# A decoder block on one core: where the MLP's bias product stands, where its second group is normed, and how many buffers hold the normed rows

## What was changed

The loads and the buffer of b1 move from the weights that are loaded in the second layer to those loaded in the first. The bias product and its add stand at the start of the second layer. Group 1's norm, centring, transposes and splits stand among the operations of pairs B and Z, and the normed rows of odd groups have buffers of their own (the split query weights of the cross attention, which are free by then). The split of w2 into high parts stands in two pieces at other places.

```diff
@@ HiddenWeights, MlpWeights
+        self.bias = sb("bias_hidden", [P, FF // P], F32)
-                      (self.lns[:], columns(ln3_s)), (self.lnb[:], columns(ln3_b))]
+                      (self.lns[:], columns(ln3_s)), (self.lnb[:], columns(ln3_b)), (self.bias[:], columns(b1))]
-        self.bias1 = sb("bias_hidden", [P, FF // P], F32)
@@ layer1
-    m_hh, m_hl = SELF.hh[:, 0], SELF.hl[:, 0]
+    m_hh, m_hl = (SELF.hh[:, 0], wcq_hi[:]), (SELF.hl[:, 0], wcq_lo[:])
@@ gpsimd
         shift(CROSS, Z)
+        mlp_rstd(1)
         residual(CROSS, Z)
         for h, t, q in mlp_rest():
-            if q == 0:
-                mlp_rstd(1)
@@ scalar
         def mlp_high(n):
             if n == 0:
                 act.wait_ge(SELF.done["v"], NP)
+            if n == 1:
+                act.wait_ge(CROSS.done["q"], NP)
             act.wait_ge(s_mt, n + 1)
-            wait(act, s_h, 4 * n)
-            nc.scalar.copy(m_hh.rearrange("p k t -> p (k t)"), T).then_inc(s_mhh, 1)
+            wait(act, s_h, 4 * (n - 1))
+            nc.scalar.copy(m_hh[n % 2].rearrange("p k t -> p (k t)"), T).then_inc(s_mhh, 1)
...
             exp(CROSS, B, j)
+        act.wait_ge(w_mlp.loaded, 16 * len(w_mlp.loads))
+        high_half(0)
         p_copy(CROSS, B, 0)
...
         p_copy(CROSS, Z, 1)
-        act.wait_ge(w_mlp.loaded, 16 * len(w_mlp.loads))
-        for raw, hi, _, scale in w_mlp.pieces:
-            split_high(nc, raw, hi, scale).then_inc(w_mlp.high, 1)
+        mlp_high(1)
+        high_half(1)
         y_high(CROSS, Z)
         hidden(0)
-        mlp_high(1)
@@ vector
+            if p == 1 and not o.cross:
+                dve.wait_ge(w_mlp.multiplied, 1)
+                nc.vector.tensor_tensor(bias_h[:], w_mlp.product, bias_h[:], ALU.add).then_inc(s_mbf, 1)
...
-        dve.wait_ge(w_mlp.multiplied, 1)
-        nc.vector.tensor_tensor(bias_h[:], w_mlp.product, bias_h[:], ALU.add).then_inc(s_mbf, 1)
         normalise(CROSS, B)
+        mlp_norm(1)
         y_low(CROSS, B)
+        mlp_centre(1)
         add_out(CROSS, B)
         normalise(CROSS, Z)
+        mlp_low(1)
         y_low(CROSS, Z)
         low_half(0)
-        mlp_norm(1)
-        mlp_centre(1)
-        gelu_low(0, 0)
-        gelu_low(0, 1)
         low_half(1)
-        gelu_low(0, 2)
-        gelu_low(0, 3)
+        for k in range(4):
+            gelu_low(0, k)
         add_out(CROSS, Z)
-        mlp_low(1)
@@ tensor
         def after(i):
             if i == -1:
+                pe.wait_ge(s_mbf, 1)
                 pe.wait_ge(s_lo, 2)
...
+        bias_product()
         for i in range(FIRST, LAST + 1):
...
         scores(CROSS, Z)
-        bias_product()
         pe.wait_ge(CROSS.done["masked"], 2 * NP)
...
         weigh(CROSS, Z)
+        mlp_transposes(1)
 
         hidden_part(0, 0)
         transpose_y(CROSS, Z)
...
         out_product(CROSS)
-        mlp_transposes(1)
```

More of the change, by code:

```diff
@@ L802, with __init__ @@
 class HiddenWeights:
-    def __init__(self, sb, sem, ln3_s, ln3_b, w1):
+    def __init__(self, sb, sem, ln3_s, ln3_b, w1, b1):
         self.raw = sb("w1_raw", [P, G, FF], F32)
@@ L828, with __init__ @@
 class MlpWeights:
-    def __init__(self, sb, sem, psum, b1, w2, b2):
+    def __init__(self, sb, sem, psum, w2, b2):
         self.w2_raw = sb("w2_raw", [P, FF // P, D], F32)
@@ L839, in __init__ @@
         self.multiplied = sem("bias1_product")
-        self.loads = [(self.w2_raw[:], w2.rearrange("(k p) n -> p k n", p=P)), (self.bias1[:], columns(b1)),
+        self.loads = [(self.w2_raw[:], w2.rearrange("(k p) n -> p k n", p=P)),
                       (self.bias2[:], b2.partition_broadcast(P))]
@@ L911, in layer1 @@
     NG, GT, M = NP // 2, 2 * TOK, FF // P
-    w1_hi, w1_lo, w2_hi, w2_lo, bias_h, bias_m = (w_hid.hi, w_hid.lo, w_mlp.w2_hi, w_mlp.w2_lo, w_mlp.bias1,
+    w1_hi, w1_lo, w2_hi, w2_lo, bias_h, bias_m = (w_hid.hi, w_hid.lo, w_mlp.w2_hi, w_mlp.w2_lo, w_hid.bias,
                                                   w_mlp.bias2)
@@ L1268, in hidden, with high_half @@
                     nc.scalar.copy(gh(n, m - 1), gf[:, m - 1:m + 1]).then_inc(s_gh, 1)
+        def high_half(n):
+            raw, hi, _, scale = w_mlp.pieces[n]
+            split_high(nc, raw, hi, scale).then_inc(w_mlp.high, 1)
         def mlp_high(n):
@@ L1487, in mlp_low @@
             dve.wait_ge(s_mhh, n + 1)
-            wait(dve, s_h, 4 * n)
-            nc.vector.tensor_tensor(m_hl.rearrange("p k t -> p (k t)"), T,
-                                    m_hh.rearrange("p k t -> p (k t)").bitcast(F32), ALU.subtract).then_inc(s_mhl, 1)
+            wait(dve, s_h, 4 * (n - 1))
+            nc.vector.tensor_tensor(m_hl[n % 2].rearrange("p k t -> p (k t)"), T,
+                                    m_hh[n % 2].rearrange("p k t -> p (k t)").bitcast(F32), ALU.subtract).then_inc(s_mhl, 1)
         def low_half(n):
@@ L1577, in _, with bias_product @@
         pe.wait_ge(s_const, 7)
+        def bias_product():
+            pe.wait_ge(w_hid.loaded, 16 * len(w_hid.loads))
+            for m in range(M):
+                for kt in range(G):
+                    last = mm(w_mlp.product[:, m:m + 1], w_hid.raw[:, kt, m * P:(m + 1) * P], w_hid.lnb[:, kt:kt + 1],
+                              start=(kt == 0), stop=(kt == G - 1))
+            last.then_inc(w_mlp.multiplied, 1)
         def after(i):
             if i == -1:
+                pe.wait_ge(s_mbf, 1)
                 pe.wait_ge(s_lo, 2)
@@ L1795, in half @@
                 scores(a, f2)
[L1797 to L1804, removed]
         def hidden_part(n, k):
@@ L1814, in hidden_part @@
                     hi, lo = w1_hi[:, kt, m * P:(m + 1) * P], w1_lo[:, kt, m * P:(m + 1) * P]
-                    mm(o, hi, m_hh[:, kt], start=(kt == 0), stop=False)
-                    mm(o, lo, m_hh[:, kt], start=False, stop=False)
-                    last = mm(o, hi, m_hl[:, kt], start=False, stop=(kt == G - 1))
+                    mm(o, hi, m_hh[n % 2][:, kt], start=(kt == 0), stop=False)
+                    mm(o, lo, m_hh[n % 2][:, kt], start=False, stop=False)
+                    last = mm(o, hi, m_hl[n % 2][:, kt], start=False, stop=(kt == G - 1))
             last.then_inc(s_h, 1)
@@ L1927, in decoder @@
                 lambda *args: enter(raw, nc.sbuf_tensor, *args), lambda name: enter(kept, nc.semaphore, name),
-                ln3_s, ln3_b, w1)
+                ln3_s, ln3_b, w1, b1)
             phase(layer0, x, ctx_2048, L0_gamma, L0_beta, L0_Wq, L0_bq, L0_Wkv, L0_bkv, L0_Wo, L0_bo, x1, w_att, w_hid)
@@ L1932, in decoder @@
                     lambda *args: enter(both, nc.sbuf_tensor, *args), lambda name: enter(kept, nc.semaphore, name),
-                    psum, b1, w2, b2)
+                    psum, w2, b2)
                 phase(layer1, ctx_2048, mask_Bx1xSxS2_ff1, w_att, w_hid, w_mlp, x1, out)
```

## What the kernel has to compute

```python
x = hidden + attention(layernorm(hidden, ln1_s, ln1_b) @ w_qkv + b_qkv) @ w_ao + b_ao
x = x + cross_attention(layernorm(x, ln2_s, ln2_b), encoder) @ w_co + b_co
ln_out = layernorm(x, ln3_s, ln3_b)
return x + gelu(ln_out @ w1 + b1) @ w2 + b2          # w1 256 x 1024, w2 1024 x 256
```

## The kernel as it stood

| what | value |
|---|---|
| median of 3 runs | 839.98 us |
| the profiled execution | 840.24 us |
| its span in the trace | 838.3 us |
| mean granted TensorE clock | 0.963 |
| TensorE busy | 773.7 us (92%) |
| VectorE busy | 551.7 us (66%) |
| ScalarE busy | 480.3 us (57%) |
| GpSimd busy | 366.1 us (44%) |

### Profiler output for the unedited kernel

The page is one execution under the profiler, slowest core; times in us unless marked ns, Lnnn a source line. Parts: engine busy times, 40 slices in busy tenths (PEclk is TensorE's granted clock), DMA queues, the critical chain, the costliest instruction groups (busy, mean ns, idle before and its releaser), DMA issues. The chain is left out here.

```text
span 838.3 us, 28385 instructions
## 1 busy us (share of the span) xinstructions
PE 773.7 (92%) x11300; PEld 672.5 (80%) x11300; DVE 551.7 (66%) x1173; ACT 480.3 (57%) x955; POOL 366.1 (44%) x503
## 2 busy tenths in 40 slices
PE   4899999999999999999995479999999988989997
PEld 3588888888888888888885368888888877889997
DVE  2677777777777777767744357878777766365552
ACT  2355655555655555555553247778787775465442
POOL 3133344323442333433324238888787875412111
PEclk9999999999999999999996689999999998689999
DMA  7311100111101111010002000000000000000001
GB/s 195 91 35 35 35 15 22 34 34 34 30 7 34 34 34 34 9 28 10 10 9 72 14 1 16 18 4 18 16 18 4 18 4 4 3 1 26 27 13 39
DMA packets 31748, 22.73 MB, mean 27 GB/s; under 512 B 13776, under 2 KB 30800, under 8 KB 31632
## 3 DMA queue, kind: packets, MB, share of 16 engines
q1 hardware_dynamic: 28992, 20.51, 8.7%
q10 hardware_dynamic: 2640, 0.53, 0.3%
HBM read 18.67 MB, written 2.10 MB: 25 GB/s over the span
## 5 line engine op out<-in xcount | busy, mean ns | idle before, releaser
L418 DVE TENSOR_REDUCE nmax<-banks 128x4 f32<-128x1024 f32 x128 | 156.5, 1223 | 63.3 <-PE banks L538 63.2
L331 ACT ACTIVATE pt<-banks 128x1024 f32<-128x1024 f32 x128 | 131.1, 1024 | 112.2 <-PE banks L579 112.2
L595 PE MATMUL banks<-vw,pt 128*64 128x65 f32 x4096 | 147.6, 225 | 0.0
L595 PEld LDWEIGHTS banks<-vw,pt 128*64 128x64 f32 x4096 | 129.8, 138 | 17.2 <-ACT pt L331 0.2
L573 PE MATMUL banks<-qh,ch 64*128 64x256 f32 x512 | 91.6, 329 | 0.5 <-ACT pt L331 0.2
L573 PEld LDWEIGHTS banks<-qh,ch 64*128 64x128 f32 x512 | 53.8, 185 | 33.7 <-issue 30.6
L579 PE MATMUL banks<-nm,first_row 64*128 64x256 f32 x512 | 78.7, 279 | 0.0
L577 PE MATMUL banks<-ql,ch 64*128 64x256 f32 x512 | 78.5, 279 | 0.0
L575 PE MATMUL banks<-qh,cl 64*128 64x256 f32 x512 | 78.4, 278 | 0.0
L317 ACT ACTIVATE qh<-banks,qbias 128x512 fp32r<-128x512 f32 x64 | 44.0, 688 | 58.8 <-PE banks L526 58.8
L231 POOL TENSOR_TENSOR rstd<-veps,neghalf 128x2 f32<-128x2 f32 x16 | 11.3, 703 | 151.7 <-DVE veps L402 151.7
(11 more groups left out here) (273 smaller groups left out, 2173.9 us busy)
## 6 DMA issues: line engine op xcount, KB each, us to landing
xd<-in_x SPq DMA_DIRECT2D x32, 128.0 KB, 2.8
cd<-in_ctx SPq DMA_DIRECT2D x32, 128.0 KB, 2.8
w_raw<-in_L_xattn_w SPq DMA_DIRECT2D x2, 1024.0 KB, 5.6
xp<-in_x SPq DMA_DIRECT2D x16, 128.0 KB, 2.1
ctx_tokens<-in_ctx SPq DMA_DIRECT2D x16, 128.0 KB, 2.2
out<-self_pT SPq DMA_DIRECT2D x8, 256.0 KB, 2.1
nm<-nmaxt SPq DMA_DIRECT2D x64, 4.0 KB
w_qkv_raw<-in_L_xattn_w_qkv SPq DMA_DIRECT2D x1, 768.0 KB, 4.9
```

What stands on the lines that cost most here:

```text
L331: nc.scalar.activation(pt[:, slot:slot + 2].rearrange("p e t q -> p e (t q)"), T, ACT.Exp).then_inc(s_exp, 1)
L418: nc.vector.tensor_reduce(out=nmax[:, n, :, j], in_=M.rearrange("p e (t k) -> p e t k", t=QT), op=ALU.max, axis=AX.X, negate=True).then_in ...
L595: last = mm(Y[d % 2][half * 64:half * 64 + 64, at:at + C0 + 1], pt[:, d % 2 * 2 + e, kt, queries:queries + 64], vw[:, p.par, n, kt, 2 * j ...
```

## A guess before measuring

The prediction took the chain of waits through TensorE's order of instructions, with one open hole, as the bound. 839.98 - 3.4 - 4.4 = 832.2 us, less perhaps 0.5 us for the half clock, gave 831.7 us, range 828.5 to 835 us.

## Timing with the edit

Run time went down by 1.1%.

The changed kernel takes 830.29 us (median of 5 runs, 828.08 to 834.58), against 840.52 us before (5 runs, 839.95 to 841.8). The medians differ by 10.2 us. The ratio, formed from the single runs of both kernels, is 0.9888, with a 95% interval of 0.9854 to 0.9922: about 9.4 us, or 1.1%, faster. The interval is wide because single runs spread: the changed kernel's over 6.5 us, and those of the kernel before, in the later comparisons, from 837.46 to 842.63 us.

A forecast was written before the change was run, and what follows sets the result against it.

The forecast's parts named there:

- The direct wait: After the last cross scores: without the bias product, pair B's transposes start at about 717.1 instead of 720.5, saving 3.4 us.
- The clock: Between 720 and 734 us: the half clock may lift earlier without the one-column matmuls, worth perhaps another 0.5 us.
- The second group: In the tail: its own buffer readies its normed rows before TensorE asks; the third group's transposes come 4.4 us earlier.
- The new limit: Behind the second group: the third group's transposes wait for centred rows, at about +15.8 us from the last weighing's end.
- Nothing paid at the start of the second layer: TensorE idles 7.58 us before 455.96; the product, beginning near 449.2, ends by 454.4 and costs nothing.
- The load of b1: The new buffer's load, moved to the first layer: claimed small and early, with no time counted for it.
- The way to the other side: Hidden products from 734.4 to 744 us run at low clock, costing 8 us: 841 us; chance of slower 0.03.

## Review

### Why the prediction was right in its direction, and which term was mis-sized

The forecast was 831.7 us, made of 3.4 us for the product's wait in the tail, 4.4 us for the second group's, 0.5 us for the clock, and nothing paid at the start of the second layer. The measured time is 830.29 us. In what follows, the head is the time up to the start of the last cross scores and the tail the time from there to the end of the span: 714.85 and 123.45 us in the trace of the kernel before, 716.96 and 111.44 us in that of the changed kernel.

**The main cause.** The bias product's leaving the tail is the larger part. With its move alone the kernel took 833.26 us against 841.33 us before. In the trace that shortens everything behind the last cross scores by 7.14 us of 12.0 us: 3.46 us because TensorE no longer runs 32 one-column matmuls ahead of transposes that are nearly ready, and 3.7 us, by subtraction, with the clock that stays full from there through the first group's hidden products. Put back into the changed kernel as extra work, the same matmuls bring 835.7 us and the half clock (0.50 from 720 to 735 us); with 64 columns each, 831.18 us and a full clock from 715 to 725 us.

**The direct wait, 3.4 us.** Right. The transposes of pair B stood 5.65 us behind the start of the last cross scores and stand 2.19 us behind it, 3.46 us less. They end up waiting for the mask product, as forecast.

**The clock, 0.5 us.** This is the step that was mis-sized. The forecast saw that the half clock might lift, but priced it at 0.5 us without working it out. Once the hold on TensorE is taken off, 3.7 us of the tail are left for it with the product's move alone, 4.4 us where the second group's part already stands, and 4.0 us with the product put back into the changed kernel's tail. These are differences of single traces. The granted clock was at 0.50 from 720 to 730 us and is at 1.00; the transposes of pair B take 1.09 us in place of 1.95 us, a weighing about 1.1 to 1.4 us in place of 1.93 us. The 14 us at half clock from 720 to 734 us would give back 7 us if TensorE were the limit throughout. About half of that comes back as time, since between the pieces TensorE waits for the other engines: in the changed kernel it is busy only 2.56 us of the 5 us from 720 us on.

**The second group, 4.4 us.** Right in mechanism and nearly in size. The forecast put the third group's transposes 15.8 us behind the end of the last weighing in place of 20.2 us. With that part alone the kernel took 835.85 us, TensorE's wait of 3.83 us ahead of the second group's hidden products is gone, the third group's transposes come 16.25 us behind the last weighing against 20.03 us in the same view of before, 3.8 us less, and the tail is 4.24 us shorter. The new limit is the one named, the third group's centred rows, with 1.61 us of wait in the changed kernel.

**Nothing paid at the start of the second layer.** Right within 0.2 us in the traces, but by luck. The forecast put the product at about 5.2 us there, "at its present half-clock pace", from its 5.16 us in the tail. That run was partly at full clock (0.75 over 715 to 720 us). At the start of the second layer, where the clock is 0.50 to 0.52, it takes 6.86 us, and it ends at 456.91 us and not at 454.4 us, about when the first transposes are ready: they start at 456.77 us with it and, in the changed kernel with the product left out, at 456.59 us. No slack is left. That kernel's median is 828.88 us, so up to 1.4 us stay open.

**The load of b1, small and early.** Open. The head of the changed kernel's trace is 2.1 us longer (716.96 us against 714.85 us): 0.8 us stand already at the first transposes of the second layer (456.77 us against 455.96 us), and the rest comes from a half clock that lasts to 467 us instead of 463 us. With the product left out the head is 716.91 us, so the product isn't it. Five traces with b1's load in the first layer have heads of 716.57 to 717.09 us. Two with the load in the second have 714.59 and 714.85 us, but a third, the kernel before with a wider product in the tail and its head unchanged, has 717.25 us. So such a difference comes without any change of the head; whether the load makes it more frequent was not shown.

**The way to the other side.** It held that the hidden products might run at half clock for a long stretch, at 841 us. In the trace, of the 830.29 us run, the opposite happened: from 710 to 750 us all stretches have a clock of 1.00. Two of the five runs took 833.28 and 834.58 us with a mean clock of 0.965 and 0.963 in place of 0.973 to 0.975. They had more time at low clock; whether in the tail or elsewhere stays open.

The sum closes: 3.46 + 3.7 for the product and 4.24 for the second group are 11.4 us of the 12.0 us of the tail, and 2.1 us longer heads leave 9.9 us, the difference of the two spans. The clock gave some 3 us more than forecast and the head took 2.1 us that were not in it. That they partly cancelled is luck, and it is why the forecast came out only 1.4 us too high.

### What to carry to other kernels

Look at a run of one-column matmuls as two costs: the time that TensorE is held, and what the granted clock does behind it. Where operands that are loaded early allow it, put such a run into a stretch where TensorE waits anyway; here it held the chain of work for 3.46 us, with a half clock behind it, at one place, and cost 0.2 us at another. When the clock changes within the stretch of a row, that row's duration is no price at either level.

A buffer shared by two successive groups ties the second group's early steps to the first one's last; give it two where spent weights leave room, and look for the next wait behind it before counting the whole hole. Here this, together with the earlier norm, made the tail 4.24 us shorter; neither was tried without the other.

### What was not expected of the hardware

Thirty-two matmuls with one streamed column took 5.12 us and were followed by a clock of 0.50 that lasted past 735 us. The same thirty-two weight loads with 64 streamed columns at the same place took 3.79 us with a clock of 1.00, although both stretches show TensorE busy for 5.00 us of 5. In all, the clock fell there in the three traces with the one-column run in the tail and stayed full from 715 to 725 us in the five others. In one of the two with 64 columns it fell later, for a part of the stretch from 725 to 730 us (0.66).

Between traces of kernels with the same head code, the time to the last cross scores differed by 2.4 us (714.85 and 717.25 us), and the clock of the stretch from 445 to 450 us was 0.79 in one and 0.69 in the other. In the longer one the clock fell while another 32 one-column matmuls ran at the end of the first layer: they took 3.54 and 1.85 us in place of 2.84 and 1.03 us.
